# The last turn's feed-forward in two token parts of 384 and 128

### What is the reference?

```python
def shift_tokens(t):
    a, s = jnp.split(t, 2, -1)
    s = jnp.pad(s, ((0, 0), (1, 0), (0, 0)))[:, :-1]
    return jnp.concatenate([a, s], -1)

def ffn_layer(x, g, bln, W1, b1, W2, b2):
    mu = x.mean(-1, keepdims=True)
    var = ((x - mu) ** 2).mean(-1, keepdims=True)
    xn = (x - mu) / jnp.sqrt(var + 1e-05) * g + bln
    hg = xn @ W1 + b1
    a, gate = jnp.split(hg, 2, -1)
    return a * jax.nn.gelu(gate, approximate=False) @ W2 + b2

for i in range(DEPTH):                       # 6 layers, x is (4, 512, 128)
    x = attn_layer(shift_tokens(x), Wqkv[i], q_scale[i], k_scale[i], Wo[i]) + x
    x = ffn_layer(shift_tokens(x), ln_g[i], ln_b[i], W1[i], b1[i], W2[i], b2[i]) + x
return x

x = x + jnp.tanh(g_xattn[0]) * _L0_xattn_ref(ctx_2048, _layernorm(x, axis=-1), mask_BxS2_ik0, L0_xattn_b)
x = x + jnp.tanh(g_ffn[0]) * _L0_ffn_ref(_layernorm(x, axis=-1), L0_ffn_Wqkv, ...)
```

### What was edited?

The feed-forward of turn 23 leaves the slots. It is written out after them (its first half product in slot (2, 1) of turn 24) and works on two parts of the tokens, `LAST`: 0 to 383 and 384 to 511. Each part has its own PSUM bank for the output product, the layer norm and the second product, and its own counts on new semaphores; the first hidden products of both parts share three banks in turn. It borrows SBUF tiles that the attention no longer needs (`sin_part`, `squares`, `rotated`). The second product of turn 22 and its `block_output` move from slot (2, 0) of turn 24 to behind the variance products of turn 23. The tails of sequences 0, 1 and 2 are placed between the steps of the last feed-forward and use banks 5, 6 and 7. The store of sequence 3 is made in two.

The diff, without the declarations of the new semaphores and the lines that only drop the bank arguments of turn 23:

```diff
         def ff_turn(it, nominal, lag):
 
-            return it - lag if 0 <= nominal - lag < TURNS else None
+            return it - lag if 0 <= nominal - lag < TURNS - 1 else None
...
@@ -302,18 +312,21 @@
...
-        def ends(t):
-
...
-            return isinstance(t, int) and t == TURNS - 1
-
-        def gate_bank(t, j):
-            return (PS_FF, PS_S, PS_PT)[j] if ends(t) else PS_FF
-
-        def lin_bank(t, j):
-            return (PS_S_ODD, PS_FF, PS_S)[j] if ends(t) else PS_FF
-
-        def w2_bank(t):
-            return PS_PT if ends(t) else PS_FF
+        LAST = ((0, 3 * P), (3 * P, TOKENS))
+        last_in, last_std = sin_part[:, 0, :], sin_part[:, 1, :]
+        last_mid, last_gate_sb = squares[:, 0, :], rotated[0:HID_MAX, 0:3, :]
+
+        def last_ln(p):
+
+            return ps[:, p, 0:LAST[p][1] - LAST[p][0]]
+
+        def last_gate_place(p, j):
+
+            return ps[0:HID_PARTS[j], 2 + j, 0:LAST[p][1] - LAST[p][0]]
+
+        def last_lin_place(p, j):
+
+            return ps[0:HID_PARTS[j], (2 if p else 5) + j, 0:LAST[p][1] - LAST[p][0]]
...
@@ -467,11 +480,16 @@
                     turn(layer, i, BATCHES * layer + i)
             turn(DEPTH, 0, TURNS)
 
-            for b in range(BATCHES):
+            for b in range(BATCHES - 1):
                 sp.wait_ge(tail_dve, b + 1)
                 sp.dma_start(out[b].rearrange("(t p) c -> p t c", p=P),
                              x_tok[:, b * BLOCKS:(b + 1) * BLOCKS, :]).then_inc(out_stored, 16)
-            sp.wait_ge(out_stored, 16 * BATCHES)
+            for p, (a, z) in enumerate(LAST):
+                b = BATCHES - 1
+                sp.wait_ge(tail_dve, BATCHES + p)
+                sp.dma_start(out[b].rearrange("(t p) c -> p t c", p=P)[:, a // P:z // P, :],
+                             x_tok[:, b * BLOCKS + a // P:b * BLOCKS + z // P, :]).then_inc(out_stored, 16)
+            sp.wait_ge(out_stored, 16 * (BATCHES - 1 + len(LAST)))
...
+            def last_square(p):
+
+                cols = slice(*LAST[p])
+                act.wait_ge(last_centred, p + 1)
+                act.activation(last_std[:, cols], last_in[:, cols], ACT.Square).then_inc(last_sq_ready, 1)
+
+            def last_seed(p):
+
+                cols = slice(*LAST[p])
+                act.wait_ge(last_var_ready, p + 1)
+                act.activation(last_std[:, cols], last_ln(p), ACT.Ln, bias=ln_eps[:, :]).then_inc(last_log_ready, 1)
+                act.wait_ge(last_log_ready, p + 1)
+                act.activation(last_std[:, cols], last_std[:, cols], ACT.Exp, scale=-0.5).then_inc(last_seed_ready, 1)
+
+            def last_gelu(p):
+
+                cols = slice(*LAST[p])
+                act.wait_ge(last_gate_kept, 3 * p + 3)
+                act.activation(last_gate_sb[:, :, cols], last_gate_sb[:, :, cols], ACT.Gelu).then_inc(last_gelu_ready, 1)
+
             turns(act, slot)
+            last_square(0)
+            last_square(1)
+            last_seed(0)
+            last_seed(1)
+            last_gelu(0)
+            last_gelu(1)
...
-                    for b in range(BATCHES - 1):
-                        tail(b)
                 if t1 is not None and (u, s) == (3, 2):
                     inverse_std(t1, 2)
-                if t2 is not None and (u, s) == (2, 0):
+                if t2 is not None and (u, s) == (2, 0) and nominal < TURNS:
                     block_output(t2)
...
-                dve.scalar_tensor_tensor(tiles[b], ps[:, b, :].rearrange("p (t c) -> p t c", c=DIM),
+                dve.scalar_tensor_tensor(tiles[b], ps[:, 5 + b, :].rearrange("p (t c) -> p t c", c=DIM),
                                          tanh_gates[:, 1:2], tiles[b], ALU.mult, ALU.add).then_inc(tail_dve, 1)
...
+            def last_input(p):
+
+                a, z = LAST[p]
+                shift = min(z, TOKENS - 1) - a
+                residual = stream[:, BATCHES - 1, :]
+                dve.wait_ge(last_product_ready, p + 1)
+                dve.tensor_tensor(last_mid[:, a:z], last_ln(p), residual[:, a:z], ALU.add)
+                if p == 0:
+                    dve.memset(last_in[DHEAD:P, 0:1], 0.0)
+                dve.tensor_tensor(last_in[0:DHEAD, a:z], ps[0:DHEAD, p, 0:z - a], residual[0:DHEAD, a:z], ALU.add)
+                dve.tensor_tensor(last_in[DHEAD:P, a + 1:a + 1 + shift], ps[DHEAD:P, p, 0:shift],
+                                  residual[DHEAD:P, a:a + shift], ALU.add).then_inc(last_in_ready, 1)
+
+            def last_centre(p):
+
+                cols = slice(*LAST[p])
+                dve.wait_ge(last_mean_ready, p + 1)
+                dve.tensor_tensor(last_in[:, cols], last_in[:, cols], last_ln(p), ALU.subtract).then_inc(last_centred, 1)
+
+            def last_normed(p):
+
+                cols, bank = slice(*LAST[p]), last_ln(p)
+                dve.wait_ge(last_seed_ready, p + 1)
+                dve.scalar_tensor_tensor(bank, bank, LN_EPS, last_std[:, cols], ALU.add, ALU.mult).then_inc(last_seeded, 1)
+                dve.wait_ge(last_seeded, p + 1)
+                dve.tensor_tensor(bank, bank, last_std[:, cols], ALU.mult).then_inc(last_reseeded, 1)
+                dve.wait_ge(last_reseeded, p + 1)
+                dve.scalar_tensor_tensor(bank, bank, -3.0, last_std[:, cols], ALU.add, ALU.mult).then_inc(last_inv_ready, 1)
+                dve.wait_ge(last_inv_ready, p + 1)
+                dve.wait_ge(ff_w_in, FF_LOADS * DEPTH)
+                dve.scalar_tensor_tensor(bank, bank, ln_g_sb[:, 0:1], last_in[:, cols], ALU.mult, ALU.mult
+                                         ).then_inc(last_scaled, 1)
+                dve.wait_ge(last_scaled, p + 1)
+                dve.tensor_scalar(last_in[:, cols], bank, -0.5, ln_b_sb[:, 0:1], ALU.mult, ALU.add
+                                  ).then_inc(last_norm_ready, 1)
...
+            def last_gate(p, j):
+
+                m, cols = HID_PARTS[j], slice(*LAST[p])
+                dve.wait_ge(last_gate_ready, 3 * p + j + 1)
+                dve.tensor_scalar(last_gate_sb[0:m, j, cols], last_gate_place(p, j), b1_sb[0:m, 1, j:j + 1], None,
+                                  ALU.add).then_inc(last_gate_kept, 1)
+
+            def last_hidden(p, j):
+
+                m, cols = HID_PARTS[j], slice(*LAST[p])
+                dve.wait_ge(last_lin_ready, 3 * p + j + 1)
+                dve.wait_ge(last_gelu_ready, p + 1)
+                dve.scalar_tensor_tensor(last_gate_sb[0:m, j, cols], last_lin_place(p, j), b1_sb[0:m, 0, j:j + 1],
+                                         last_gate_sb[0:m, j, cols], ALU.add, ALU.mult).then_inc(last_hidden_ready, 1)
+
+            def last_output(p):
+
+                cols = slice(*LAST[p])
+                dve.wait_ge(last_w2_ready, p + 1)
+                dve.scalar_tensor_tensor(last_mid[:, cols], last_ln(p), b2_sb[:, 0:1], last_mid[:, cols], ALU.add,
+                                         ALU.add).then_inc(last_kept, 1)
...
             turns(dve, slot)
-            tail(BATCHES - 1)
+            last_input(0)
+            last_input(1)
+            last_centre(0)
+            last_centre(1)
+            tail(0)
+            last_normed(0)
+            tail(1)
+            last_gate(0, 0)
+            last_normed(1)
+            last_gate(0, 1)
+            last_gate(0, 2)
+            block_output(TURNS - 2)
+            for j in range(len(HID_PARTS)):
+                last_gate(1, j)
+            tail(2)
+            for p in range(len(LAST)):
+                for j in range(len(HID_PARTS)):
+                    last_hidden(p, j)
+                last_output(p)
+            for p in range(len(LAST)):
+                last_tail(p)
...
-                if t2 is not None and (u, s) == (2, 0):
+                if t2 is not None and (u, s) == (2, 0) and nominal < TURNS:
                     second_product(t2)
...
                 turn_probs(it, nominal, u, s, K)
+                if (nominal, u, s) == (TURNS, 2, 1):
+                    last_product(0, 0)
...
-                if (nominal, u, s) == (TURNS, 3, 1):
-                    for b in range(BATCHES - 1):
-                        tail(b)
...
             def tail(b):
 
                 pe.wait_ge(stream_ready, TURNS + b + 1)
+                pe.wait_ge(pT_kept, PER_TURN * TURNS)
+                pe.wait_ge(exp_ready, PER_TURN * TURNS)
                 for i in range(BLOCKS):
-                    last = nc.tensor.transpose(ps[:, b, i * P:(i + 1) * P], stream[:, b, i * P:(i + 1) * P], ident)
+                    last = nc.tensor.transpose(ps[:, 5 + b, i * P:(i + 1) * P], stream[:, b, i * P:(i + 1) * P], ident)
                 last.then_inc(tail_pe, 1)
 
+            def last_product(p, half):
+
+                a, z = LAST[p]
+                pe.wait_ge(summed_ready, PER_TURN * TURNS)
+                pe.wait_ge(wo_in, 16 * DEPTH)
+                pe.wait_ge(o_kept, 2 * BLOCKS * (TURNS - 1) + 2 * z // P)
+                for j in range(4 * half, 4 * half + 4):
```

(120 more changed lines are left out.)

### What does the profiler show before the change?

The page is one execution under the profiler, slowest core; times in us unless marked ns, Lnnn a source line. Parts: engine busy times, 40 slices in busy tenths (PEclk is TensorE's granted clock), DMA queues, the critical chain, the costliest instruction groups (busy, mean ns, idle before and its releaser), DMA issues.

```text
span 1805.5 us, 79745 instructions
## 1 busy us (share of the span) xinstructions
PE 1620.9 (90%) x30164; PEld 1134.0 (63%) x30164; DVE 1487.9 (82%) x3447; ACT 1432.4 (79%) x5315; POOL 946.8 (52%) x1841
## 2 busy tenths in 40 slices
PE   5689989999899899898998998998999989989986
PEld 5566666666666666566666666666666666666652
DVE  8788888887888888789889888888788888798863
ACT  3498887887878878788789789788798887787871
POOL 2365645645455456366465555564564554555530
PEclk9699999999999999999999999999999999999998
DMA  4022222222222222222222222222222222212210
GB/s 117 25 74 63 60 51 62 58 65 64 54 62 52 56 73 58 61 53 60 63 51 70 73 53 56 62 59 63 63 62 59 53 49 64 62 49 54 51 47 24
DMA packets 205149, 106.30 MB, mean 59 GB/s; under 512 B 33894, under 2 KB 202340, under 8 KB 204772
## 3 DMA queue, kind: packets, MB, share of 16 engines
q1 hardware_dynamic: 202660, 100.14, 22.1%
q10 hardware_dynamic: 2112, 1.05, 0.2%
HBM read 18.38 MB, written 1.05 MB: 11 GB/s over the span
## 4 chain that ended last, share of the span: by engine, by line
PE 50%; ACT 24%; DVE 10%; issue 9%; SPq 4%; DMA 1%; POOL 1%; ACTq 0%; DVEq 0%; POOLq 0%
PE ps L1444 12%; ACT exps L780 11%; PE ps L1456 8%; PE ps L1301 7%; PE ps L1332 5%; PE ps L1379 4%; PE ps L1475 3%; PE ps L1366 3%; PE ps L1498 3%; PE ps L1292 2%; ACT attn_T L819 2%; DVE neg_max L1006 2%; ACT L754 2%; PE ps L1464 2%; ACT k_T L770 1%
## 5 line engine op out<-in xcount | busy, mean ns | idle before, releaser
L780 ACT ACTIVATE exps<-ps,neg_max 128x64 f32<-128x64 f32 x1536 | 466.2, 328 | 117.7 <-DVE neg_max L1006 116.0
L575 POOL TENSOR_TENSOR probs<-exps,inv_sum 128x256 f32<-128x256 f32 x384 | 236.7, 617 | 601.4 <-DVE inv_sum L1012 599.0
L590 POOL TENSOR_TENSOR rotated<-rotated,twice_inv_norm 128x512 f32<-128x512 f32 x384 | 400.4, 1043 | 28.1 <-POOL twice_inv_norm L566 0.4
L780 ACT ACTIVATION_READ_ACCUMULATOR exps<-ps,neg_max 128x1 f32 x1536 | 336.9, 219 | 0.0
L1444 PE MATMUL ps<-wqkv_high,shifted_low 128*128 128x512 f32 x576 | 287.0, 498 | 8.0 <-DVE rotated L1067 6.3
L1029 DVE TENSOR_TENSOR sin_part<-ps,rot 128x256 f32<-128x256 f32 x768 | 286.7, 415 | 7.1 <-ACT squares L828 5.0
L1058 DVE TENSOR_TENSOR ps<-ps,rot 128x512 f32<-128x512 f32 x384 | 266.4, 694 | 2.3 <-issue 0.4
L1067 DVE TENSOR_TENSOR rotated<-ps,sin_part 128x512 f32<-128x512 f32 x384 | 261.3, 680 | 0.5 <-issue 0.3
L1038 DVE TENSOR_REDUCE norm<-squares 128x8 f32<-128x512 f32 x384 | 259.5, 676 | 0.0
L828 ACT ACTIVATE squares<-ps 128x512 f32<-128x512 f32 x384 | 241.4, 629 | 20.9 <-PE ps L1444 20.7
L1332 PE MATMUL ps<-q_buf,v_moved 64*64 64x32 f32 x9216 | 216.8, 221 | 40.3 <-ACT exps L780 30.5
(11 more groups left out here) (156 smaller groups left out, 2924.7 us busy)
## 6 DMA issues: line engine op xcount, KB each, us to landing
v_moved<-v_tokens SPq DMA_DIRECT2D x768, 64.0 KB, 2.1
v_moved<-v_tokens SPq DMA_DIRECT2D x764, 32.0 KB, 1.9
wqkv_raw<-in_L_ffn_Wqkv_dram SPq DMA_DIRECT2D x48, 192.0 KB, 2.6
wo_sb<-in_L_ffn_Wo_dram SPq DMA_DIRECT2D x6, 512.0 KB, 4.7
shifted<-stream SPq DMA_DIRECT2D x24, 128.0 KB, 2.7
shifted<-stream SPq DMA_DIRECT2D x24, 127.8 KB, 2.9
w_sb<-in_L_ffn_W_dram SPq DMA_DIRECT2D x6, 341.0 KB
x_tok<-in_x_dram ACTq DMA_DIRECT2D x4, 256.0 KB, 5.2
```

The lines of the kernel that those rows point to most:

```text
L590: pool.tensor_tensor(rotated[:, cs, :].rearrange("p (h d) -> p h d", h=8), rotated[:, cs, :].rearrange("p (h d) -> p h d", h=8), twice_inv ...
L780: last = act.activation(exps[:, s % 2, j, :], ps[:, scores_bank(s), j * KT:(j + 1) * KT], ACT.Exp, bias=neg_max[:, s % 2, j:j + 1], accum_ ...
```

### What were the times without the change?

| | before |
|---|---|
| time, median of 3 runs | 1806.85 us (1806.44 to 1810.99) |
| profiled execution: its own time | 1807.32 us |
| profiled execution: span | 1805.5 us |
| mean granted TensorE clock | 0.981 |
| busy: PE / DVE / ACT / POOL | 1620.9 (90%) / 1487.9 (82%) / 1432.4 (79%) / 946.8 us (52%) |
| chain that ended last, share of the span | PE 50%, ACT 24%, DVE 10%, issue 9%, rest 7% |

### What was expected?

From 1760 us on, one dependent chain of PE, DVE and ACT bounds the kernel. Gains of 2.6, 3.0, 2.3, 2.5 and 0.6 make 11.0 us; the clock may take 2 back, leaving about 9: 1798 us, range 1794.5 to 1802.5.

### What happened to the run time?

The kernel now needs 0.74% less time.

| | before | after |
|---|---|---|
| median, runs of this comparison | 1806.85 us (1805.66 to 1810.99, 5 runs) | 1795.1 us (1793.06 to 1797.24, 5 runs) |
| profiled execution: its own time | 1807.32 us | 1795.47 us |
| profiled execution: span | 1805.5 us | 1793.6 us |
| mean granted clock | 0.981 | 0.987 |
| busy: PE / DVE / ACT / POOL | 1620.9 / 1487.9 / 1432.4 / 946.8 us | 1616.7 / 1490.6 / 1434.8 / 948.8 us |

The ratio of the times is 0.9926 (95% interval 0.9912 to 0.994). Applied to 1806.85 us that is 13.4 us less, 10.8 to 15.9.

What follows compares the result with a forecast made beforehand.

Steps and rivals of the forecast that it cites:

- the first two terms: Ahead of the first part's layer norm: moving turn 22's second product, 2.6 us, and starting 384 tokens without block 3, 3.0 us.
- The second product of turn 22 leaves the way of the last attended values: Ahead of the last attended values: 2.58 us of PE goes into PE's idle time in the layer norm, gaining 2.6 us.
- The first 384 tokens need no copies of block 3, and narrower products: Output product: half products of 2.8 us instead of 3.7, without block 3's copies (0.6 us twice), gaining 3.0 us.
- The clock may take 2 us back, at W1 and W2: PE's later products: gaps before them may bring the 0.50 clock seen before at W1 and W2, losing 2 us.
- Layer norm: 2.3 us: First addition to normed input, 11.1 us: eight DVE and three ACT steps shrink by a fifth, gaining 2.3 us.
- Tails in gaps and narrower gate, gelu and hidden work: 2.5 us: Ahead of the last gate: three tails (2.06 us) enter gaps, first part's work narrows, small DVE operations added; gains 2.5 us.
- The end: 0.6 us: Kernel end: little overlap, since the first part's output is listed ahead of the second part's hidden work; gains 0.6 us.
- The way to the other side, 1809 us: From output product on, scattered matmuls keep 0.50 clock: about 7.4 us there, 4 in layer norm and W1; slower: 0.03.

### Why was the prediction right in direction and wrong in size?

The prediction was 1798 us, 8.85 us less than 1806.85, with a range down to 1794.5. The ratio of the first comparison, 0.9926, puts the changed kernel at 1793.5 us, 13.4 us less: below the range.

**The main cause of the outcome.** The last turn's feed-forward and what follows it got shorter: from the end of the last turn's exponents (the last ones that ScalarE computes for the attention) to the end of the program it took 45.7 us before and 38.0 us after, and 38.1 us in a second profile of the changed kernel. That is the part of the gain that belongs to the change, 7.75 us, and a second comparison of the times gave 0.9955 (0.9939 to 0.9972), 8.1 us.

By the times most of it is the split of the last feed-forward into 384 and 128 tokens: the changed kernel with one part of 512 tokens gave 0.9988 (0.9974 to 1.0002) where the split one gave 0.9955, and with the second product of turn 22 back in its old place 0.9978 without the split and 0.9952 with it. That is 6.0 and 4.7 us for the split: the first 384 tokens start without the copies of the last block, and each step on them is narrower (in the traces 3.25 us up to the first output product and 1.93 us in the layer norm). The move of that product shows in neither pair (0.9955 against 0.9952, 0.9988 against 0.9978). What is left without split and move, the tails in the gaps and the other tiles and banks, gave 0.9978 (0.9962 to 0.9993), 4.0 us. The unchanged program against itself came out 0.0017 off, 3 us, so each single figure is good to about that; the split was seen twice.

The rest of the first comparison is not explained by the change: in its pair of profiles 4.15 us lay ahead of the last exponents, in work that the change leaves alone. A second profile of the unchanged program reached that point at 1763.8 us instead of 1759.8, one of the changed program at 1760.3 instead of 1755.6. Much of the excess goes with the granted clock of the timed runs: the five runs of the first comparison had 0.984 to 0.987 (mean 0.986), the seven of the second 0.977 to 0.987 (mean 0.983). The one among the seven with 0.987 took 1795.08 us, as the first five did (1793.06 to 1797.24), and within the 32 runs of the kernel before the time falls by about 0.9 us for each 0.001 of the clock. Why the first five had so high a clock stays open.

**The step that failed** is the one that was put at nothing without a reason: the sum took all that lies ahead of 1760 us as equal in every execution and set 9 us off against one median, with 3.5 us to the lower end. The pair of profiles has 4.15 us there, in which the change has no part. Single executions of the kernel before spread from 1801.3 to 1812.9 us (32 runs), and when the same program was compared with itself the ratio came out as 1.0017 with an interval of 1.0002 to 1.0031. The forecast gain of 9 us is near what the traces (7.75) and the second comparison (8.1) show, but part of that is luck: the first two terms arrived as 1.9 us of 5.6, and the clock at W1 and W2, entered as a loss of 2 us, turned out a gain. The range was too narrow for a first comparison of five runs a side.

Step by step, within the changed stretch:

- *The second product of turn 22 leaves the way of the last attended values: 2.6 us.* Too large. At the high clock it is 1.25 us: with the product back in its old place the first part's output product ended 10.64 us behind the last exponents, without it 9.39 (in the kernel that is the changed one but for VectorE's work on the three tails, put together). With the product gone, the next transposition on TensorE waits for ScalarE's copy of the one before (0.39 us, starting 0.6 us behind the last exponents), so half of the 2.6 us turned into a wait.
- *The first 384 tokens need no copies of block 3, and narrower products: 3.0 us.* About right on its own. At the high clock, two parts ended the first output product at 9.39 us and one part of 512 tokens at 12.64, so 3.25 us.
- Together these two were 5.6 us, and 1.9 us arrived (14.10 to 12.17). The clock took 2.78 us: in both profiles of the changed kernel it fell to 0.50 within a microsecond of the end of the last exponents and stayed there for 6.8 us, so the attended values took 1.86 us instead of 1.06 and the first half product 4.28 and 4.41 instead of 2.58. PE had been busy for 3.5 of the 5 us ahead of it in the second of them. With the second product of turn 22 put back, that stretch ran at 1.00. That its absence makes the clock fall there is not shown: the kernel with the tails together lacks it too, and had its low stretch just ahead of the last exponents instead.
- *The clock may take 2 us back, at W1 and W2.* The size was near, the place wrong, and at the named place the sign too. W1 and W2 ran at 1.00 after the change. For W1 the moved product, which fills the layer norm's idle time, is what decides, as far as eight profiles show it: in the four profiles with it there W1's first products ran at 1.00, in the four with the product in its old place at 0.50 (on 512 tokens 2.84 against 5.39 us). For W2 it is not: on 512 tokens W2 takes 2.86 us at 1.00 with the product in either place, against 4.55 before; which of the other edits brought that was not isolated. The loss came at the place the product had left. The Trainium skill, "TensorE: Matmul & The Clock Gate", Part 1, has the gate let through either half or all of the clock, 1.2 or 2.4 GHz, by how busy PE has been. The traces agree in the two levels: a single W1 product of 384 columns takes 0.92 us at 1.00 and 1.64 with the product put back at 0.50.
- *Layer norm: 2.3 us.* 1.94 measured (11.14 to 9.20), all of it from narrower steps: DVE's take 0.55 to 0.64 us in place of 0.68 to 0.77, ScalarE's 0.53 to 0.59 in place of 0.64 to 0.70, the two mean products 0.93 in place of 1.14. With one part it is 11.13 us. The forecast's 2.3 does not follow from its own prices: a fifth of eight steps of 0.7 us and three of 0.66 is 1.5 us, and 2.0 with the two mean products.
- *Tails in gaps and narrower gate, gelu and hidden work: 2.5 us.* 2.65 measured (10.92 to 8.27), but not for the reason given. One part of 512 tokens has 8.41 us here, so the split adds 0.14. The gain is the tails (put together again they cost 1.06 us) and W1's clock.
- *The end: 0.6 us.* 1.2 measured (9.56 to 8.33). One part has 7.91 us, so splitting the end costs 0.4 us, and W2's clock gives the gain.
- *The way to the other side, 1809 us: the low clock holds from the output product through layer norm and W1, 11.4 us.* It did come, on the attended values and the first half product, but for 6.8 us only: it cost 2.78 us, and layer norm and W1 ran at 1.00.

Put the other way, by one profile each, the last stretch goes from 45.72 us to 43.60 (the tails into gaps, other tiles and banks; 1.65 of it at the end of the kernel, with W2 at the high clock), to 40.09 (the second product of turn 22 moved), to 37.97 (the split). The split by itself is worth 4.9 us at the high clock, an estimate from 40.09, 37.97 and the 2.78 us that the clock took, and the times bear it out (4.7 and 6.0 us). The 3.5 us of the move they do not: the low clock lay on other instructions in each profile, and over many executions nothing of the move is left. With two parts the profiles even have it as a loss of 1.1 us.

### What carries over to other kernels?

Where single executions of a program spread by 10 us, a gain of 8 is read from the traces, from a point that both have in common to the end, and from the times of many runs, and not from the difference of two spans; and a range has to allow for what lies ahead of that point. Work of TensorE that leaves the critical path also leaves a gap: look at what runs just behind the gap, since the clock that it finds there may cost more than the work did (here 2.78 us against 1.25, in the two profiles in which the low clock lay there), and at what runs behind the new place, which may gain. Here the times show nothing of the move. Where the low clock lies differs from one execution to the next, so what a step is worth is read from the times of kernels with and without it, in more than one combination, and the trace says why. Splitting a dependent chain in a large first part and a small second one pays where the first part can start earlier and each step gets narrower; where the order of an engine's queue makes the second part wait for the first, as at this kernel's end, it costs a little.

### What did the runs show of the hardware?

The same instructions up to the first part's output product took 9.39 us in one kernel and 12.17 and 12.30 us in two profiles of another that differs only behind them; what differs is the place of the stretch at 0.50 (ahead of the last exponents in the first, behind them in the others), and the attended values and the first half product alone make 2.5 us of the 2.78. The same page of the Trainium skill, "TensorE: Matmul & The Clock Gate", Part 1, says that what the gate goes by runs freely and is not reset when a kernel starts, which is why the point at which the clock changes varies between runs. The traces here fit that: the low stretch began 7.6 us ahead of the last exponents in the first of these profiles and 0.5 and 0.8 us behind them in the other two. The kernel before shows it too: its W2 product took 4.55 us in one profile and 5.50 in the other.
